# GpSimd in the prologue of a fused attention-gain and convolution kernel: the low part of w3 ahead of the first pair's residual

**Trace summary.** The page is one execution under the profiler, slowest core; times in us unless marked ns, Lnnn a source line. Parts: engine busy times, 40 slices in busy tenths (PEclk is TensorE's granted clock), DMA queues, the critical chain, the costliest instruction groups (busy, mean ns, idle before and its releaser), DMA issues.

```text
span 401.1 us, 6009 instructions; the slowest of 8 cores (397.9 to 401.1 us)
## 1 busy us (share of the span) xinstructions
PE 361.0 (90%) x2192; PEld 358.0 (89%) x2192; DVE 268.6 (67%) x689; ACT 223.2 (56%) x345; POOL 119.8 (30%) x161
## 2 busy tenths in 40 slices
PE   0272399899999999999999999999999999999995
PEld 0272399799999999999999999999999999999995
DVE  4869895749955896759855895669755854392104
ACT  1634895456565745764754755663666561583113
POOL 0045079306500390009200560029000740048000
PEclk9995599899999999999999999999999999999999
DMA  7970404401600044003500040004000210004004
GB/s 196 335 264 18 143 10 154 145 16 51 242 30 0 2 164 160 0 2 135 187 1 2 0 163 0 2 1 162 0 2 0 85 77 2 0 2 161 2 0 160
DMA packets 8525, 30.82 MB, mean 77 GB/s; under 512 B 816, under 2 KB 2224, under 8 KB 8112
## 3 DMA queue, kind: packets, MB, share of 16 engines
q1 hardware_dynamic: 8496, 30.44, 21.5%
HBM read 17.59 MB, written 12.85 MB: 76 GB/s over the span
## 4 chain that ended last, share of the span: by engine, by line
PE 87%; DVE 6%; ACT 3%; DMA 2%; issue 1%; SPq 1%; DVEq 0%; ACTq 0%
PE conv_ps L942 37%; PE conv_ps L960 16%; PE conv_ps L914 12%; PE gram_ps L842 6%; PE conv_ps L919 6%; PE corner_ps L847 4%; PE gram_ps L855 2%; DVE x_ring L617 2%; DMA x_ring<-x 2%; PE gram_ps L857 1%; DVE d L694 1%; PE stat_ps L899 1%; PE gram_ps L865 1%; PE corner_ps L872 0%; PE gram_ps L881 0%
## 5 line engine op out<-in xcount | busy, mean ns | idle before, releaser
L942 PE MATMUL conv_ps<-h_parts,w_hi 128*128 128x364 f32 (+2 forms) x576 | 149.2, 341 | 0.0
L334 POOL TENSOR_SCALAR x_ring<-x_ring,u_scale,u_shift 128x196 f32<-128x196 f32 x128 | 95.4, 760 | 25.7 <-DVE fb_lo L666 25.6
L942 PEld LDWEIGHTS conv_ps<-h_parts,w_hi 128*128 128x128 f32 x576 | 102.1, 191 | 0.0
L942 PE MATMUL conv_ps<-h_parts,w_lo 128*128 128x364 f32 (+2 forms) x288 | 96.3, 334 | 0.0
L960 PE MATMUL conv_ps<-h_parts,w_both 128*128 128x392 f32 x384 | 71.4, 342 | 0.7 <-DVE h_parts L720 0.7
L960 PEld LDWEIGHTS conv_ps<-h_parts,w_both 128*128 128x128 f32 x384 | 68.1, 188 | 1.5 <-DVE h_parts L720 1.4
L319 POOL TENSOR_TENSOR u_scale<-scale,ones 128x2 f32<-128x2 f32 x8 | 1.6, 197 | 180.4 <-DVE scale L654 180.4
L942 PEld LDWEIGHTS conv_ps<-h_parts,w_lo 128*128 128x128 f32 x288 | 55.1, 191 | 0.0
L446 ACT ACTIVATE z<-conv_ps 128x392 f32<-128x392 f32 x32 | 16.4, 512 | 51.2 <-PE conv_ps L919 32.8
L720 DVE TENSOR_TENSOR h_parts<-z,h_parts 128x392 fp32r<-128x392 f32 x32 | 19.3, 602 | 35.9 <-ACT h_parts L459 35.7
L469 ACT ACTIVATE z<-conv_ps 128x392 f32<-128x392 f32 x64 | 31.6, 500 | 20.1 <-PE conv_ps L960 14.1
(11 more groups left out here) (109 smaller groups left out, 513.1 us busy)
## 6 DMA issues: line engine op xcount, KB each, us to landing
x_ring<-x SPq DMA_DIRECT2D x14, 784.0 KB, 7.6
out<-x_ring SPq DMA_DIRECT2D x14, 784.0 KB, 3.7
x_ring<-weights SPq DMA_DIRECT2D x1, 2304.0 KB, 20.0
x_ring<-weights SPq DMA_DIRECT2D x2, 1024.0 KB, 15.9
x_ring<-x SPq DMA_DIRECT2D x4, 392.0 KB, 6.0
out<-x_ring SPq DMA_DIRECT2D x4, 392.0 KB, 2.6
const<-consts SPq DMA_DIRECT2D x1, 132.0 KB, 7.2
const<-consts SPq DMA_DIRECT2D x1, 64.0 KB, 5.1
```

The source lines that it names most:

```text
L334: last = nc.gpsimd.tensor_scalar(at[:, j], at[:, j], u_scale[:, n % 2:n % 2 + 1], u_shift[:, n % 2, j:j + 1], ALU.mult, ALU.add)
L942: last = nc.tensor.matmul(to, w2[w][:, k, 3 * dy + dx, m * P:(m + 1) * P], h1[f][:, k, top + dy - 1:bottom + dy - 1, 2 * (left + dx - 1):2 ...
```

**Old kernel.**

- median of 3 runs: 415.34 us (402.54 to 415.6)
- profiled execution, its own time: 402.83 us
- its span, slowest core (core 1): 401.1 us
- spans of the cores: 397.9 to 401.1 us
- TensorE matmul busy: 361.0 us (90%)
- VectorE busy: 268.6 us (67%)
- ScalarE busy: 223.2 us (56%)
- GpSimd busy: 119.8 us (30%)
- share of TensorE in the chain that ended last: 87%

**Task.**

```python
# layer 0, per sample; _gn is a group norm over 32 groups; S = 14*14 = 196, 1024 channels
f = _gn(x)
G = einsum('bks,bkt->bst', f, f)
d2 = maximum(sq[:, :, None] + sq[:, None, :] - 2.0 * G, 0.0)     # squared distances
D_ = sqrt(d2) * dist
D = D_ / sum(D_, axis=1)
...                                   # newM = D @ M0, kept from the first step on
x = x + M * f
# layer 1, per sample; kerv2d(x, w) = (conv(x, w) + 1)**2
g = _gn(x)
h = bn(kerv2d(g, w1))                 # 1x1, 1024 -> 256
h = bn(kerv2d(h, w2))                 # 3x3, 256 -> 256
h = bn(kerv2d(h, w3))                 # 1x1, 256 -> 1024
x = x + (h + g)
```

**Patch.** GpSimd's stream after the low parts of w2 is put in another order. Before: the terms of pair 0, the residual of samples 0 and 1, then the low part of w3. After: the low part of w3 (as soon as its high part is there), the terms of pair 0, then a wait until VectorE has clamped the distances of samples 0 to 3 (`clamped` at 4), then the residual of samples 0 and 1. `clamped` is counted up by the last instruction of `clamp(n)`.

```diff
             for k in range(MC):
                 w2_lo_of(k)
             pool.wait_ge(bn_chain, 9)
-            u_terms_of(0)
-            u_of(0)
-            u_of(1)
             pool.wait_ge(w3_hi, 1)
             nc.gpsimd.tensor_tensor(w3_parts[1].rearrange("p k j o -> p (k j o)"), w3_raw,
                                     w3_parts[0].rearrange("p k j o -> p (k j o)").bitcast(F32), ALU.subtract
                                     ).then_inc(w3_lo, 1)
+            u_terms_of(0)
+
+            pool.wait_ge(clamped, 4)
+            u_of(0)
+            u_of(1)
             for t in range(1, pairs):
                 u_terms_of(t)
                 u_of(2 * t)
```

**Effect.** Slower: a run takes 0.74% more time than it did.

The kernel became slower: the ratio to the kernel before is 1.0074, 95% interval 1.0045 to 1.0103, which on the profiled 402.8 us is 3.0 us. Its four runs took 405.61, 405.75, 405.82 and 419.83 us.

What follows compares the result with a forecast made beforehand. The prediction took TensorE's idle time and clock to bound the kernel: +5.3 us for the new hold less 3.4 us for the removed one gave +1.9 us on 402.8, so 404.7 us, range 399.5 to 417.

Steps and rivals of the forecast that it cites:

- Who bounds the kernel: Whole kernel: TensorE, 90% busy and 87% of the last chain, sets the end; only its idle time and clock count.
- What was removed: At sample 3's clamp, held 2.79 us by GpSimd: TensorE's 1.8 us wait and 1.6 us at half clock go, 3.4 us.
- What was added, the hold: At pair 0's start, w3's low part holds VectorE's all-SBUF instructions 4.5 us; TensorE idles about 3.7 us.
- What was added, the clock: Behind the new hole at pair 0: the same clock loss as at the old hole, 1.6 us, making 5.3 us.
- The sum: Whole kernel: +5.3 us added less 3.4 us removed, +1.9 us on the profiled 402.8, so 404.7 us.
- The residual: Moved to about 72 to 84 us: over before the first add at 93.9, holding VectorE only tenths at a time.
- The way to the other side: At pair 0's start, VectorE's addition and h_parts slip ahead of w3's low part or aren't held: 399.4 us.

**Why the prediction was right in its direction and too small in its size.**

The main cause of the measured outcome is this. The low part of w3, one GpSimd tensor_tensor of 4.54 us, was moved from a place where it held one VectorE clamp to a place where it holds the very first work of pair 0. VectorE's two-column addition went from 0.16 to 4.47 us, TensorE stood idle 3.8 us behind it in the slowest core, and then all eight cores ran at half clock, which took 3.4 us of full-speed time from five of them and 1.7 us from three. The hole that the move closed was smaller: 0.6 to 2.0 us of idle time, with the clock lost in one core. With only that instruction cut into eight, in the new order, the kernel took 400.8 us instead of 405.75.

- **Who bounds the kernel.** It was said that only TensorE's idle time and its clock count. Right: its busy time is 361.0 us before and 361.5 us after, and both prices were found in idle and clock.
- **What was removed.** The hold of sample 3's clamp was priced at 3.4 us: 1.8 us of idle and 1.6 us at half clock. With the low part of w3 computed for 8 of 2048 columns, so that nothing holds the clamp, the kernel took 399.6 us, 3.2 us less than the profiled 402.83 (3.7 us by the ratio, 2.5 to 4.8). Right, though for the slowest core only: core 1 set the time before, and it alone had lost its clock at this place in the profiled execution. The median of the eight spans fell by 1.65 us (398.7 to 397.05). Other executions of the kernel before took 401.43 to 403.64 us; in the two under 402 us no core's span was over 399.8 us, so that there the hold was worth about 1.9 us to the slowest core.
- **What was added, the hold.** A wait of 4.5 us was forecast for the statistics and the first h_parts, and an idle time of 3.7 us behind it. The slowest core's trace shows 4.47 and 2.5 + 1.3 = 3.8 us (over the eight cores 4.47 to 4.51, and 2.4 to 3.9). Right. The Trainium skill's GPSIMD Engine Reference, section Specifications, says that GpSimd shares its SBUF interfaces with VectorE and contends with VectorE instructions in a two-port mode or with two SBUF inputs; the held two-column addition has two SBUF inputs and fits it. The clamp's tensor_scalar has one, so it fits only if it ran in a two-port mode, which no run here shows. The two instructions just ahead of the clamp, each with one input in PSUM, took 0.36 and 0.21 us while the same GpSimd instruction ran.
- **What was added, the clock: the step that failed.** The loss of clock was taken over unchanged from the hole of before, 1.6 us. Behind the new hole the slowest core stood at 0.50 for about 6 us, 3.4 us of full-speed time against 1.7 before. With filler matmuls in the hole the clock stayed at 1.00 and the time fell from 405.75 to 403.4 us. That makes the clock's part 2.3 us at the least, since in five cores the fillers held up useful matmuls by 0.6 to 0.8 us. In core 0, where they didn't, the kernel from the first matmul behind the hole to the end took 337.2 instead of 340.1 us, 2.9 us less. So the term is 2.3 to 2.9 us, not 1.6. The size of the loss did not follow the length of the hole: three cores that idled 3.4 to 3.5 us lost 1.7 us, and two that idled 2.4 us lost 3.4. What decides it, these runs don't show.
- **The sum.** The new hold as a whole, idle time and clock, costs 405.75 - 399.6 = 6.15 us where 5.3 was forecast. Less the 3.2 us that were removed, it is the measured difference, 2.95 us, where +1.9 was forecast; the ratio gives 3.0 us, 1.8 to 4.1 by its interval, so the forecast lies at the interval's lower end. The point 404.7 us was 1.1 us low: 0.85 in the new hold and 0.2 in the old one, priced at 3.4. That the time lies inside the stated range says little: its upper bound of 417 came from the spread of the three times before and from no term of the sum.
- **The residual.** It was said to be over before the first add and to hold VectorE by tenths only. Right in effect: with the residual back at 63 to 73 us, and the order otherwise as changed, the kernel took 405.18 to 406.06 us. It ran at 77.6 to 90.9 us, later than the 72 to 84 forecast, which had left out that the new hole also delays the clamp it waits for; it was still over ahead of the first add at 96.8.
- **The way to the other side.** It was that the addition and h_parts would slip in ahead of the low part, at 399.4 us. The addition started 0.1 us after the low part in the slowest core and was held, and so it was in all eight cores.

**What to carry to other kernels.**

Before a long GpSimd instruction on SBUF is moved away from a VectorE instruction that it holds, read from VectorE's timeline which all-SBUF instruction stands at the new place, and what TensorE needs from it: one of two columns there can cost as much as one of thousands. A hole in TensorE's work is priced with the clock behind it, core by core, and the clock loss that one core showed behind another hole is no price for it: here the loss was 0, 1.7 or 3.4 us, and the length of the hole did not tell which. If the long instruction can be cut into pieces, put a wait between them: at the old place that turned a loss of 0.5% into a gain of 0.7%.

**What the runs showed of the hardware that was not expected.**

- Cutting a GpSimd instruction does not by itself let VectorE in. Eight tensor_tensor pieces of 0.7 us without waits between them held one VectorE tensor_scalar for 2.6 to 4.0 us, to the end of the last piece, in all eight cores. With a semaphore wait between pieces the same instruction took 0.32 to 0.85 us.
- The same pieces, also without waits but placed right behind w2's low part, let VectorE in within one piece. Why these two streams behave differently wasn't settled. There VectorE had all-SBUF work at hand as the first piece began, while in the other it had been idle (3.25 us in core 1) before the two PSUM instructions ahead of the clamp; no run separated that.
- The hold works both ways: when VectorE got in, the eight pieces took 7.65 us (one of them 2.37) instead of 5.56, and with waits between them 8.0 to 9.5, of which the waits' own time isn't told apart.
- Idle times of 0.6 to 2.0 us on TensorE left the clock up in seven cores of the profiled execution and dropped it in one (1.8 us idle), while 2.0 us idle in another kept it. With the eight pieces at the old place, 1.6 us of idle time in one core was followed by a loss of 1.7 us and 3.0 us in another by none. So at these lengths the loss can't be told from the length of the hole alone.
